# Four row buffers instead of two in the routing stage of a graph-attention and mixture-of-experts kernel

**Trace summary.** One profiled execution on the slowest core, in us unless ns is written; L12 is line 12 of the kernel. 1 busy time (PEld: TensorE's weight loads), 2 busy tenths in 40 slices (PEclk: granted clock), 3 DMA queues, 4 the chain that ended last, 5 costly groups with the idle time before them and its releaser, 6 DMA issues.

```text
span 1137.2 us, 27160 instructions
## 1 busy us (share of the span) xinstructions
PE 928.9 (82%) x5661; PEld 814.5 (72%) x5662; DVE 630.6 (55%) x2159; ACT 578.4 (51%) x1571; POOL 591.7 (52%) x981
## 2 busy tenths in 40 slices
PE   2575675575672269999999999999889999899996
PEld 2475565564562247888888888888768888788885
DVE  3586776776674323444444444444334444688886
ACT  3474464464461134555555555555445556455553
POOL 2227557657656724555545545445435554566654
PEclk9786766766765579999999999999999999999998
DMA  7855655644648375333343433334644331777775
GB/s 252 289 187 188 218 181 183 225 179 177 230 178 288 128 265 200 111 110 108 112 152 120 167 108 108 112 108 156 226 160 144 108 102 38 208 209 203 208 207 149
DMA packets 80562, 193.40 MB, mean 170 GB/s; under 512 B 14094, under 2 KB 51598, under 8 KB 76432
## 3 DMA queue, kind: packets, MB, share of 16 engines
q1 hardware_dynamic: 57872, 129.95, 36.8%
q0 software_dynamic: 21504, 61.90, 14.5%
q10 hardware_dynamic: 1152, 1.18, 0.3%
HBM read 103.43 MB, written 91.64 MB: 172 GB/s over the span
## 4 chain that ended last, share of the span: by engine, by line
PE 62%; DMA 11%; POOL 8%; DVE 8%; issue 6%; ACT 2%; SPq 2%; ACTq 0%; POOLq 0%; DVEq 0%
PE bank L1172 16%; PE bank L1173 15%; PE bank L1174 15%; POOL lists L497 8%; PE bank L1154 5%; PE bank L1190 5%; DMA lists<-ring,pos 5%; DMA ring<-split_w 2%; DMA xs<-lists 2%; PE bank L1128 2%; PE bank L1120 1%; DVE ring L729 1%; PE bank L1110 1%; ACT ring L636 1%; DMA ring<-routed 1%
## 5 line engine op out<-in xcount | busy, mean ns | idle before, releaser
L522 POOL DMA_INDIRECT routed<-ysb,dest x208 | 204.4, 983 | 267.6 <-issue 222.3
L497 POOL DMA_INDIRECT lists<-ring,pos x192 | 192.6, 1003 | 132.1 <-DVE pos L932 76.4
L669 ACT ACTIVATE hTh<-bank 128x256 fp32r<-128x256 f32 x272 | 104.5, 384 | 257.8 <-PE bank L1190 257.8
L1005 DVE TENSOR_TENSOR hTl<-bank,hTh 128x256 fp32r<-128x256 f32 x272 | 115.1, 423 | 209.5 <-ACT hTh L669 209.0
L1172 PE MATMUL bank<-ring,xTh 128*128 x416 | 184.5, 444 | 1.6 <-issue 1.5
L999 DVE TENSOR_TENSOR xTl<-bank,xTh 128x256 fp32r<-128x256 f32 x272 | 114.8, 422 | 113.6 <-ACT xTh L664 111.7
L1173 PE MATMUL bank<-ring,xTl 128*128 x416 | 166.4, 400 | 0.0
L1174 PE MATMUL bank<-ring,xTh 128*128 x416 | 165.1, 397 | 0.0
L664 ACT ACTIVATE xTh<-bank 128x256 fp32r<-128x256 f32 x272 | 104.5, 384 | 96.2 <-PE bank L1154 96.2
L1172 PE MATMUL bank<-ring,hTh 128*128 x416 | 134.5, 323 | 0.0
L533 POOL TENSOR_TENSOR ring<-ring 128x256 f32<-128x256 f32 x128 | 99.2, 776 | 64.1 <-DMA ring<-routed 59.1
(11 more groups left out here) (146 smaller groups left out, 1977.4 us busy)
## 6 DMA issues: line engine op xcount, KB each, us to landing
xs<-lists SPq DMA_DIRECT2D x208, 144.0 KB
split_w<-ring SPq DMA_DIRECT2D x16, 1536.0 KB, 6.1
ring<-split_w SPq DMA_DIRECT2D x16, 1536.0 KB
ring<-routed SPq DMA_DIRECT2D x64, 384.0 KB, 3.9
ring<-in_weights SPq DMA_DIRECT2D x17, 768.0 KB, 8.1
X<-in_x POOLq DMA_DIRECT2D x16, 512.0 KB, 4.8
out<-X SPq DMA_DIRECT2D x64, 128.0 KB, 3.7
routed<-ysb,dest POOLq DMA_INDIRECT x208
```

Of the source, the lines that this page charges most:

```text
L497: nc.gpsimd.indirect_dma_start(out=lists, out_offset=bass.IndirectOffsetOnAxis(ap=pos[p][:, i:i + 1], axis=0), in_=x2[p][:, j, :], in_offs ...
L522: nc.gpsimd.indirect_dma_start(out=routed, out_offset=bass.IndirectOffsetOnAxis(ap=dest[u][:, 0:1], axis=0), in_=ysb[u % 4][:], in_offset= ...
L669: nc.scalar.activation(hTh[:, u % 2].rearrange("p k t -> p (k t)"), p_hT[u % 2][:, 0:FF], ACT.Copy).then_inc(s_hh, 1)
L1005: nc.vector.tensor_tensor(hTl[:, u % 2].rearrange("p k t -> p (k t)"), p_hT[u % 2][:, 0:FF], hTh[:, u % 2].rearrange("p k t -> p (k t)").b ...
```

**Timings so far.**

| what | value |
|---|---|
| median of 3 runs | 1140.22 us |
| profiled execution, its span | 1137.2 us |
| busy: PE, DVE, ACT, POOL | 82%, 55%, 51%, 52% |
| the 192 scatters into the lists (L497) | 192.6 us busy, 1003 ns each; idle before them 132.1 us, of it 76.4 us until the positions of L932 |
| before the normalisation of L636 | idle 82.2 us in 8 waits, until a DMA into the lists had landed |
| TensorE transposes of L1120 | idle before them 93.1 us, until ACT L636 |
| granted clock and DMA share, 180 to 240 us | 0.66, 0.55 (196 GB/s) |
| the same, 420 to 480 us | 0.97, 0.51 (173 GB/s) |

**Task.**

```python
def _L0_gnn_ref(X, A, W, a):
    h = jnp.einsum('bnf,fo->bno', X, W)
    ...
    e = jax.nn.leaky_relu(e, ALPHA) + NEG * (1.0 - adj)[None, :, :]
    out = jnp.einsum('bij,bjo->bio', jax.nn.softmax(e, axis=-1), h)
    return jnp.concatenate([out, h], axis=-1)

def _L0_ffn_ref(x, gate_w, expert_bias, ...):
    xf = x.reshape(-1, D)
    shared_out = _swiglu(xf @ shared_gate_up.T) @ shared_down.T
    affinity = jax.nn.sigmoid(xf @ gate_w.T)
    _, sel = jax.lax.top_k(affinity + expert_bias, TOP_K)
    sel_aff = jnp.take_along_axis(affinity, sel, axis=1)
    gating = sel_aff / (sel_aff.sum(axis=-1, keepdims=True) + 1e-09)
    ...                                  # every expert's _swiglu network on every token
    routed_out = jnp.einsum('tk,tkd->td', gating, sel_out)
    return (shared_out + routed_out).reshape(B, S, D)

x = x + _L0_gnn_ref(_layernorm(x), adj, ...)
x = x + _L0_ffn_ref(_layernorm(x), ...)
```

**Modification.** The row buffers, the position tiles and the semaphores that count landed scatters become four each (`XB = 4`), and group n uses number n mod 4. The two added row buffers lie in ring slot 3, so the weights of the fourth expert are loaded after all scatters have landed, no longer with the first three. The loop over the groups is written out for all engines, since a loop body of two groups could not name four buffers.

```diff
+XB = 4
...
-        pos = [sb(f"pos_{i}", [P, GS * TOP], I32) for i in range(2)]
+        pos = [sb(f"pos_{i}", [P, GS * TOP], I32) for i in range(XB)]
...
         x2 = [in_slot(3, i * GS * ROW, GS, ROW) for i in range(2)]
+        x2 += [in_slot(-1, i * GS * ROW, GS, ROW) for i in range(XB - 2)]
...
-        s_scat = [sem(f"scattered{i}") for i in range(2)]
+        s_scat = [sem(f"scattered{i}") for i in range(XB)]
...
         def each_group(eng, body):
-            for n in range(-4, 2):
+            for n in range(-4, GROUPS):
                 body(n, n % 2, n // 2)
-            with eng.Fori(1, (GROUPS - 4) // 2) as i:
-                sums = {}
-                body(Group(eng, 2 * i, 0, sums), 0, i)
-                body(Group(eng, 2 * i, 1, sums), 1, i)
-            for n in range(GROUPS - 4, GROUPS):
-                body(n, n % 2, n // 2)
...
-            for e in range(EARLY):
+            for e in range(EARLY - 1):
                 wait(sp, s_w, 16 * e)
                 sp.dma_start(ring[:, e].bitcast(F32), split_w[e]).then_inc(s_w, 16)
...
-            sp.wait_ge(s_scat[0], 16 * GROUP_SCATTERS * (GROUPS // 2))
-            sp.wait_ge(s_scat[1], 16 * GROUP_SCATTERS * (GROUPS // 2))
+            for i in range(XB):
+                sp.wait_ge(s_scat[i], 16 * GROUP_SCATTERS * (GROUPS // XB))
+            wait(sp, s_w, 16 * (EARLY - 1))
+            sp.dma_start(ring[:, EARLY - 1].bitcast(F32), split_w[EARLY - 1]).then_inc(s_w, 16)
...
-                            out=lists, out_offset=bass.IndirectOffsetOnAxis(ap=pos[p][:, i:i + 1], axis=0),
-                            in_=x2[p][:, j, :], in_offset=None).then_inc(s_scat[p], 16)
+                            out=lists, out_offset=bass.IndirectOffsetOnAxis(ap=pos[a % XB][:, i:i + 1], axis=0),
+                            in_=x2[a % XB][:, j, :], in_offset=None).then_inc(s_scat[a % XB], 16)
...
-                wait(act, s_scat[p], 16 * GROUP_SCATTERS * r)
+                wait(act, s_scat[b % XB], 16 * GROUP_SCATTERS * (b // XB))
...
```

More of the change, by code:

```diff
@@ L99, in wait @@
         def wait(eng, s, value):
-            if isinstance(value, Group):
-                value = value + 0
             if not (isinstance(value, int) and value <= 0):
@@ L287, in build @@
         xg = x.rearrange("(g j) p d -> g p j d", j=GS)
[L289 to L307, removed]
         def later(n, k):
-            return n + k if isinstance(n, int) else n.at(k)
+            return n + k
         def each_group(eng, body):
-            for n in range(-4, 2):
-                body(n, n % 2, n // 2)
-            with eng.Fori(1, (GROUPS - 4) // 2) as i:
-                sums = {}
-                body(Group(eng, 2 * i, 0, sums), 0, i)
-                body(Group(eng, 2 * i, 1, sums), 1, i)
-            for n in range(GROUPS - 4, GROUPS):
+            for n in range(-4, GROUPS):
                 body(n, n % 2, n // 2)
         def ahead(n, p, r, lag):
-            if isinstance(n, int) and not 0 <= n + lag < GROUPS:
+            if not 0 <= n + lag < GROUPS:
                 return None
@@ L631, in norm2 @@
                 act.wait_ge(s_x1[8], b + 1)
-                wait(act, s_scat[p], 16 * GROUP_SCATTERS * r)
+                wait(act, s_scat[b % XB], 16 * GROUP_SCATTERS * (b // XB))
                 for j in range(GS):
                     t = 4 * b + j
-                    last = nc.scalar.activation(x2[p][:, j, 0:D], X1[:, bass.ds(t, 1)].squeeze(1), ACT.Identity,
+                    last = nc.scalar.activation(x2[b % XB][:, j, 0:D], X1[:, bass.ds(t, 1)].squeeze(1), ACT.Identity,
                                                 bias=ln2[:, bass.ds(t, 1), 1], scale=ln2[:, bass.ds(t, 1), 0])
@@ L895, in route10 @@
                 dve.wait_ge(s_rt[9], a + 1)
-                nc.vector.tensor_tensor(x2[p][:, :, TAG:GATE], tag2[:],
+                nc.vector.tensor_tensor(x2[a % XB][:, :, TAG:GATE], tag2[:],
                                         tagbase[:].unsqueeze(2).to_broadcast([P, GS, E]), ALU.add)
@@ L907, in route12 @@
                 dve.wait_ge(s_rt[11], a + 1)
-                nc.vector.tensor_tensor(x2[p][:, :, GATE:ROW], aff[:], den[:, 2].unsqueeze(2).to_broadcast([P, GS, E]),
+                nc.vector.tensor_tensor(x2[a % XB][:, :, GATE:ROW], aff[:], den[:, 2].unsqueeze(2).to_broadcast([P, GS, E]),
                                         ALU.mult).then_inc(s_rt[12], 1)
@@ L931, in positions3 @@
                 dve.wait_ge(s_pos[2], a + 1)
-                nc.vector.tensor_copy(pos[p][:], posf[:].rearrange("p j k -> p (j k)")).then_inc(s_pos[3], 1)
+                nc.vector.tensor_copy(pos[a % XB][:], posf[:].rearrange("p j k -> p (j k)")).then_inc(s_pos[3], 1)
             def split_next(e, p, r):
@@ L1119, in transpose_x2 @@
                     for j in range(GS):
-                        last = nc.tensor.transpose(p_t[k][:, j * P:(j + 1) * P], x2[p][:, j, k * P:(k + 1) * P], ident)
+                        last = nc.tensor.transpose(p_t[k][:, j * P:(j + 1) * P], x2[b % XB][:, j, k * P:(k + 1) * P], ident)
                 last.then_inc(s_t2, 1)
```

**Outcome.** The edit saved 4.5% of the run time.

The changed kernel takes 1088.22 us (median of 4 runs, 1083.52 to 1093.11), against 1138.81 us for the kernel before in the same comparison. The ratio is 0.9548, with a 95% interval of 0.9505 to 0.959: about 51 us less. The profiled execution has a span of 1084.9 us, against 1137.2 us.

A forecast was written before the change was run, and what follows sets the result against it. Routing was held bound by waits for landed scatters, then by two nearly equal limits, 17.3 us a group. 1140.2 - 49 + 5 gave about 1096 us, stated as 1097 for possibly longer landings; range 1083 to 1116.

The forecast's parts named there:

- The main cause: Routing stage: normalisation waits for scatters of group b-2, ScalarE idle 10.74 us every second group; four buffers remove it, 49 us less.
- The step after the change: Routing stage: without the wait a group takes 17.3 us, from two nearly equal limits; fifteen groups take 259.5 us, not 308.9.
- The 17.15 us step of the kernel before: Routing stage: the step between normalisations without the wait, taken as one of two remaining limits, 17.15 us a group.
- GpSimd's own term: Routing stage: twelve scatters about 15.2 us, with the addition of 1.20 us and gaps about 16.7 us a group.
- The late weights: After the last scatter: fourth expert's 6.82 us load delays the next load, partly hidden behind padding stores; 5 us charged.
- The rival: Routing stage: weight copies, row loads and scatters collide, steps stay near 21 us, late load makes 1146 us; slower 0.03.

**Why the prediction was right.**

The forecast was 1097 us in a range of 1083 to 1116 us; the change measured 1088.22 us.

**The main cause, shown.** With two row buffers the second normalisation of a group waited until the scatters of the group two before it had landed. ScalarE stood 82.2 us in 8 such waits, TensorE and VectorE behind it, and GpSimd ran out of positions in every second group. With four buffers this wait is gone, and the stretch from the first to the last list scatter shrank from 322.8 to 269.2 us, by 53.6 us. With the loop written out but two buffers kept, the kernel took 1141.23 us (ratio 0.9992) and ScalarE waited 80.2 us in 8 waits again. With three buffers the stretch was 269.3 us and the ratio 0.9564. So it is the wait, and neither the loop nor the depth beyond three buffers. How long a buffer was held can be read in the chain that ended last, kernel before (start us, us, what). The group whose normalisation starts at 186.42 us has its first scatter at 205.37 us, and this is the end of its scatters:

```profile
205.37 0.99 POOL lists L497
...
218.07 2.04 POOL lists L497
220.41 7.92 DMA lists<-ring,pos
```

From the last issue it takes 7.92 us until all has landed, and only then, at 228.58 us, does the next normalisation into this buffer start. So one group holds its buffer for 42.2 us: 19.0 us from the normalisation through transposes, routing and positions to the first scatter, 15.0 us of scatters, and 8 us of landing. With two buffers two steps cannot be shorter than that, and the short and the long step are together just this long, 17.15 + 25.01 = 42.2 us. Three buffers give three steps, 51 us at 17.1 us each. In the kernel with three the last scatter of a group starts at most 39.7 us after its normalisation; with 8 us of landing, an estimate from the kernel before, that is 48 us. So the third buffer already ends the wait, with some 3 us to spare.

**The step after the change.** The prediction took 17.3 us a group, from two limits held to be nearly equal: the 17.15 us of a step without the wait, and some 16.7 us of GpSimd's work. The step came out at 17.1 us: the forecast had the size right to 0.2 us. For the fifteen groups from the first scatter of the first to the first scatter of the last it was 333.40 - 78.11 = 255.3 us where 259.5 us were forecast. That accounts for 4.2 us of the 9 us by which the forecast was too high.

**Which limit it was: here a step of the reasoning missed.** The 17.15 us step of the kernel before was taken for a limit of the other engines. It is GpSimd that sets the pace: in the changed kernel the chain that ended last consists, from 180 to 300 us, of GpSimd's scatters, its additions and their issue and of nothing else. With three more additions of 735 ns each on GpSimd in every group, 33.9 us in all, the same stretch took 304.0 us, 34.8 us more, and the kernel 1126.70 us (ratio 0.986). With 17.5 us more on VectorE it took only 4.8 us more, and GpSimd was still never short of positions. A step of the kernel before was no measure of the other engines' own pace: the slow step, less its wait, was 25.01 - 10.74 = 14.3 us, the fast one 17.15 us, and neither of the two stands for both. GpSimd's own term was a little too small: the forecast's 16.7 us held some 0.4 us of gaps. From the trace, 12 scatters 1.26 us apart and 1.2 us of addition make about 16.3 us; the other 0.8 us of the 17.1 are two scatters a group that stall during VectorE's long instructions (last section). That the two wrong terms lay so close together, 17.15 and 16.7 us, is luck, and so is the small error of the step.

**The late weights.** The prediction charged 5 us for loading the fourth expert's weights only after the last list scatter, since part of the 6.8 us load would hide behind the padding stores. Against the kernel before less is seen: the 25th result scatter starts 84.11 us after the last list scatter, before it was 84.27 us, and all that follows the last list scatter took 1084.9 - 347.31 = 737.6 us, before 1137.2 - 401.11 = 736.1 us. That is 0 to 1.5 us where 5 were charged. With the two added buffers put into other memory, and the weights loaded early, the 25th was at 82.7 us; so the late load by itself costs 1.4 us there and 2.8 us at the last result scatter, less than the runs can tell (1088.37 us, ratio 0.9523, against 0.9548). Such distances differ by 2 to 3 us between two executions with the same second stage, so none of these differences is sharp.

Two things had been taken otherwise. The load hides behind nothing, it takes the place of the padding stores: before, these were issued until 404.5 us, 3.4 us after the start of the last list scatter, and now they are out at 343.3 us, 4.0 us ahead of it. And the loads of the next four experts follow one another in either kernel, so that what the first tiles lose is mostly made up while those loads are waited for. This is the term of the sum that was mis-sized, by 3.5 to 5 us; with the 4.2 us of the steps it makes up most of the 9 us.

**The rival.** The prediction's strongest way to the other side was that weight copies, row loads and scatters, packed into 17 us, collide and hold the step near 21 us. Between 180 and 240 us the DMA share went from 0.55 to 0.67 and the rate from 196 to 243 GB/s, and the step shrank all the same. The granted clock of TensorE rose there from 0.66 to 0.77, while TensorE was busy for 46.1 of the 60 us instead of 34.2. In the changed kernel this sets nothing, for TensorE is not in the chain that ended last between 180 and 300 us. In the kernel before it was a part of the time for which a buffer was held (two of its lines, the transposes of the normalised rows and the routing scores, were 16% of the chain from 180 to 235 us); what a higher clock would have given there, no run shows.

**What to carry to other kernels.**

Where the reader of a buffer is a DMA, count the buffer's whole life, from its first write until the last read has landed: here 19 us until the first scatter, 15 us of scatters and 8 us of landing, 42 us in all, against a step of 17 us. The life divided by the step that remains without the wait, rounded up, was the number of buffers needed: three. The sign of one too few in a profile was a long and a short step in turn, with a DMA ending the wait in the long one. Once such a wait is gone, sum up what the engine that issues the DMAs does in a step: it is likely to be the next limit, and work given to it is then paid in full. And a transfer moved behind the last barrier should be priced by when its successor can start, not by its own duration.

**What the runs showed of the hardware.**

A list scatter occupies GpSimd for 0.96 us. Those that start while VectorE runs a long instruction with two inputs from SBUF take longer, until some 0.84 us after that instruction's end. All 25 list scatters of the changed kernel that took over 1.1 us, and all 8 of the kernel before, end so, to within 0.06 us. In the changed kernel (timeline of VectorE; the weights' split, and the addition of the mask):

```profile
208.55 1.75 DVE L706 TENSOR_TENSOR ring<-ring 128x1536 fp32r<-128x1536 f32 x1
...
213.73 0.69 DVE L721 TENSOR_TENSOR ring<-ring,mask 128x512 f32<-128x512 f32 x1
```

The scatter that starts at 209.70 us takes 1.44 us and ends at 211.14 us, 0.84 us after 210.30; the one that starts at 213.97 us takes 1.28 us and ends at 215.25 us, 0.83 us after 214.42. In the kernel before, one that starts at 218.07 us takes 2.04 us and ends 0.84 us after the same split, 219.27 us. The mean scatter rose from 1003 to 1031 ns with the change, and with the added VectorE work to 1056 ns. It also goes the other way: with that added work an instruction on four columns takes 1.31 us instead of 0.15 us, from 201.62 us until GpSimd's addition ends at 202.90 us.

The Trainium skill, "SBUF — State Buffer", section "Who interferes with whom", says that a VectorE instruction with two SBUF inputs contends with a GpSimd instruction that reads SBUF, over a shared pair of ports that works as an exclusive lock. These traces agree, with the numbers above. The same section of the Trainium skill infers that a `tensor_tensor` does not hold up the generation of a DMA's descriptors. The indirect scatters here, whose offsets lie in SBUF, are held up as a whole, to 1.28 to 2.04 us; no run separated the reading of the offsets from the writing of the descriptors, so which of the two waits stays open.
